# Graph layers on eight cores: first loads whole, row sums divided out as per-partition scales, steps reordered

## The diff under test

The first group's x and W1 are each loaded by one transfer instead of two halves on two queues: W1 stands second on the first queue, x second on the other. The transposed adjacency and x of groups 2 and 3 no longer share a semaphore. The division by the row sums is moved: with the hop's matrix called A and the row sums D, each product of D^-1 A is done as D^-1 (A D^-1) D. GpSimd multiplies the transposed adjacency by the inverse sums, which now lie along its partitions (`scaled_adjacency`); `scale_h` puts the row sums into the scale of the first operand; and the third hop and the last multiple are scaled back, graph by graph, with a scale per partition. `spread_inverse` and `normal_adjacency` are gone. The lists of all four engines are reordered; of them only the ends that matter here are shown.

```diff
-        both_in = [sem_of(f"both_in{k}") for k in (2, 3)]
-        x_in, at_in, loads_of = x_in + both_in, at_in + both_in, (1, 1, 2, 2)
+        x_in, at_in = ([sem_of(f"{n}_in{k}") for k in range(GROUPS)] for n in ("x", "at"))
...
-        row_sum, row_inv = (sb(n, [P, GROUPS, G]) for n in ("row_sum", "row_inv"))
+        row_sum, row_inv, h_scale, h0_scale = (sb(n, [P, GROUPS, G]) for n in (
+            "row_sum", "row_inv", "h_scale", "h0_scale"))
...
-        def normal_at(k):
-            return factor_points[:, :, k].rearrange("p f s n -> p f (s n)")
-
-        def in_halves(ap):
-            return ap.rearrange("p (f s) n -> p f (s n)", f=2)
+        def by_pair(ap):
+            return ap.rearrange("p (f s) n -> p f s n", f=2)
...
             sp.dma_start(tile("at", 0), w["at"][0]).then_inc(at_in[0], 16)
-            sp.dma_start(tile("x_rows", 0)[:, own(0)], w["x"][0][:, own(0)]).then_inc(x_in[0], 16)
-            sp.dma_start(w1t[:, 0:H0 // 2], w["w1t"][:, 0:H0 // 2]).then_inc(w1t_in, 16)
+            sp.dma_start(w1t, w["w1t"]).then_inc(w1t_in, 16)
             load_graphs(1)
...
-                pe.wait_ge(x_in[k], 16 * (2, 1, 2, 2)[k])
+                pe.wait_ge(x_in[k], 16)
...
-            def spread_inverse(k):
-                until(pe, "tz", k)
-                pe.wait_ge(sem["row_inv"], 2 * (k + 1))
-                for g in range(G):
-                    last = pe.transpose(bank_b(k)[:, g, :], row_inv[:, k, g:g + 1].to_broadcast([P, P]), ident[:])
-                last.then_inc(sem["inv_ps"], 1)
-
             def y1_t(k):
-                until(pe, "at_n", k)
                 until(pe, "y1", k)
...
             def hop(k, n):
                 until(pe, ("ht", "t2", "t1")[n - 1], k)
+                if n == 1:
+                    until(pe, "at_n", k)
...
-            keep_clock(3, 0); keep_clock(3, 1); neighbours(0); set_gram(0); keep_clock(3, 2); set_w1(0)
-            set_gram_b(0); gram(0); neighbours(1); keep_clock(3, 3); keep_clock(3, 4); square_sums(0); neighbours(2)
-            neighbours(3); gram(1); set_prop(0); spread_rms(0); hidden(0, 0); gram(2); square_sums(1)
...
+            keep_clock(3, 0); keep_clock(3, 1); keep_clock(3, 2); keep_clock(3, 3); keep_clock(3, 4); neighbours(0)
+            set_gram(0); set_w1(0); set_gram_b(0); keep_clock(3, 5); gram(0); neighbours(1); square_sums(0)
+            neighbours(2); hidden(0, 0); gram(1); neighbours(3); spread_rms(0); hidden(1, 0); square_sums(1)
...
-            gate_conv(1, Z_GATE); odd_taps(2, 0); spread_inverse(0); spread_inverse(1); odd_taps(2, 1); distances(2)
-            y1_t(0); gate_nmp(1, N_GATE); gate_conv(1, N_GATE); odd_taps(3, 0); odd_taps(3, 1); gather(2)
...
-            gate_x(3, R_GATE); gate_nmp(3, R_GATE); gate_conv(3, R_GATE); gate_x(3, Z_GATE); gate_nmp(3, Z_GATE)
-            gate_conv(3, Z_GATE); gate_nmp(3, N_GATE); gate_conv(3, N_GATE); spread_inverse(3); hop(2, 1)
-            gather3(0); gather3(1); y1_t(3); hop(2, 2); prop_in(3); hop(2, 3); hop(3, 1); hidden3(0, 1)
-            hidden3(0, 0); hop(3, 2); down3(0, 0); hop(3, 3); down3(0, 1); hidden3(1, 0); gather3(2); hidden3(1, 1)
...
+            gate_conv(3, Z_GATE); gate_nmp(3, N_GATE); gate_conv(3, N_GATE); prop_in(2); gather3(0); hop(2, 1)
+            y1_t(3); prop_in(3); hop(2, 2); gather3(1); hop(2, 3); hop(3, 1); hidden3(0, 1); hidden3(0, 0); hop(3, 2)
+            hidden3(1, 0); hop(3, 3); hidden3(1, 1); down3(0, 0); down3(0, 1); gather3(2); down3(1, 0); down3(1, 1)
...
             act.dma_start(cols_ident[:], w["cols_ident"]).then_inc(cols_in, 16)
-            act.dma_start(tile("x_rows", 0)[:, own(1)], w["x"][0][:, own(1)]).then_inc(x_in[0], 16)
-            act.dma_start(w1t[:, H0 // 2:], w["w1t"][:, H0 // 2:]).then_inc(w1t_in, 16)
+            act.dma_start(tile("x_rows", 0), w["x"][0]).then_inc(x_in[0], 16)
...
-                    nc.scalar.activation(to, tile("ht", k), ACT.Identity, bias=column("prop_b"),
-                                         scale=column("prop_k", 0)).then_inc(sem["w0h"], 1)
+                    act.wait_ge(sem["row_inv"], 3 * (k + 1))
+                    for g in range(G):
+                        last = nc.scalar.activation(to[:, g, :], tile("ht", k)[:, g, :], ACT.Identity,
+                                                    bias=column("prop_b"), scale=h0_scale[:, k, g:g + 1])
+                    last.then_inc(sem["w0h"], 1)
...
-            def normal_adjacency(k):
-                until(dve, "inv_ps", k)
-                dve.wait_ge(at_in[k], 16 * loads_of[k])
-                V.tensor_tensor(normal_at(k), in_halves(bank_b(k)), in_halves(tile("at", k)), ALU.mult
-                                ).then_inc(sem["at_n"], 1)
+            def scale_h(k):
+                until(dve, "r1", k)
+                dve.wait_ge(sem["row_inv"], 3 * (k + 1))
+                V.tensor_tensor(h_scale[:, k], rstd[1][:, k], row_sum[:, k], ALU.mult).then_inc(sem["h_scale"], 1)
 
             def scaled_h(k):
                 until(dve, "in_ps", k)
-                until(dve, "r1", k)
-                V.tensor_tensor(tile("ht", k), bank_a(k), rstd[1][:, k].unsqueeze(2).to_broadcast([P, G, P]), ALU.mult
+                until(dve, "h_scale", k)
+                V.tensor_tensor(tile("ht", k), bank_a(k), h_scale[:, k].unsqueeze(2).to_broadcast([P, G, P]), ALU.mult
...
+                elif n == 2:
+                    V.tensor_tensor(to, psum, tile("w1h", k), ALU.add).then_inc(sem["t1"], 1)
                 else:
-                    V.tensor_tensor(to, psum, tile(("w1h", "w0h")[n - 2], k), ALU.add
-                                    ).then_inc(sem[("t1", "prop")[n - 2]], 1)
+                    for g in range(G):
+                        last = V.scalar_tensor_tensor(out=to[:, g, :], in0=psum[:, g, :],
+                                                      scalar=row_inv[:, k, g:g + 1], in1=tile("w0h", k)[:, g, :],
+                                                      op0=ALU.mult, op1=ALU.add)
+                    last.then_inc(sem["prop"], 1)
 
...
             def row_inverse(k):
                 until(dve, "row_sum", k)
                 V.tensor_scalar(row_sum[:, k], row_sum[:, k], ROW_SUM_EPS, None, ALU.add).then_inc(sem["row_inv"], 1)
-                dve.wait_ge(sem["row_inv"], 2 * k + 1)
+                dve.wait_ge(sem["row_inv"], 3 * k + 1)
                 V.reciprocal(row_inv[:, k], row_sum[:, k]).then_inc(sem["row_inv"], 1)
+                dve.wait_ge(sem["row_inv"], 3 * k + 2)
+                V.tensor_scalar(h0_scale[:, k], row_inv[:, k], column("prop_k", 0), None, ALU.mult
+                                ).then_inc(sem["row_inv"], 1)
...
-            set_bn(0); add_eps(1); add_eps(2); add_eps(3); rms(0); rms(1); rms(2); rms(3); x_bias(0); x_bias(1)
...
+            def scaled_adjacency(k):
+                until(pool, "left", k)
+                until(pool, "right_own", k)
+                pool.wait_ge(sem["row_inv"], 3 * (k + 1))
+                pool.wait_ge(at_in[k], 16)
+                Q.tensor_tensor(factor_points[:, :, k], by_pair(tile("at", k)), by_pair(
+                    row_inv[:, k].unsqueeze(2).to_broadcast([P, G, P])), ALU.mult).then_inc(sem["at_n"], 1)
...
+            add_eps(1); add_eps(2); set_bn(0); add_eps(3); rms(0); set_pads(0); rms(1); rms(2); rms(3); x_bias(0)
+            x_bias(1); norm(0, 0); norm(1, 0); x_bias(2); shifted_x1(0); x_bias(3); norm(2, 0); add_odd(0); norm(3, 0)
+            edge_weights(0); scaled_adjacency(0); shifted_x1(1); shifted_x1(2); add_odd(1); edge_weights(1)
```

More of the change, by code:

```diff
@@ L560, in set_gram @@
             def set_gram(k):
-                pe.wait_ge(w1t_in, 32)
+                pe.wait_ge(w1t_in, 16)
                 for c in range(H0):
@@ L603, in _ @@
[L603 to L607, removed]
@@ L628, in _ @@
-            keep_clock_late(0, 2); keep_clock_late(1, 0); keep_clock_late(1, 1); keep_clock_late(1, 2)
+            keep_clock(3, 0); keep_clock(3, 1); keep_clock(3, 2); keep_clock(3, 3); keep_clock(3, 4); neighbours(0)
+            set_gram(0); set_w1(0); set_gram_b(0); keep_clock(3, 5); gram(0); neighbours(1); square_sums(0)
+            neighbours(2); hidden(0, 0); gram(1); neighbours(3); spread_rms(0); hidden(1, 0); square_sums(1)
+            set_prop(0); hidden(0, 1); gram(2); gram(3); hidden(0, 2); square_sums(2); spread_rms(1); hidden(0, 3)
@@ new lines, in _ @@
+            hidden(2, 0); hidden(1, 1); spread_rms(2); square_sums(3); hidden(1, 2); hidden(3, 0); hidden(2, 1)
+            hidden(1, 3); down(0, 0); spread_rms(3); hidden(2, 2); down(0, 1); hidden(3, 1); down(1, 0); down(1, 1)
+            down(0, 2); down(0, 3); down(1, 2); hidden(3, 2); down(1, 3); down(2, 0); hidden(2, 3); down(2, 1)
+            down(2, 2); x1_t(0); down(3, 0); hidden(3, 3); down(3, 1); conv1(0); down(3, 2); x1_t(1); down(2, 3)
+            messages(0); down(3, 3); codes(0); codes(1); conv1(1); odd_taps(0, 0); odd_taps(0, 1); messages(1)
@@ new lines, in _ @@
```

(50 more changed lines are left out.)

101 lines of the change are left out of this document (32 added, 69 removed).

## What the kernel has to compute

```
x = layernorm(x + L0(x, adj))   # adj @ x, W1 (128x512), rms norm, silu, W2
x = layernorm(x + L1(x, adj))   # two convolutions, exp(-distance) messages, gated unit
x = layernorm(x + L2(x, adj))
x = layernorm(x + L3(x, adj))   # adj @ x, W1 (128x256), relu, W2

def L2(h, adj):
    h_trans = einsum('bni,oi->bno', h, W)
    row_sum = adj.sum(axis=2, keepdims=True) + 1e-9
    adj_norm = adj / row_sum
    curr = h_trans
    out = conv_w[0] * curr
    for k in range(1, 4):
        curr = einsum('bnm,bmo->bno', adj_norm, curr)
        out = out + conv_w[k] * curr
    out = out + conv_b[0]
    return where(out >= 0, out, 0.2 * out)
```

## The kernel as it stood

| what | before |
|---|---|
| time, median of 3 (range) | 173.28 us (172.9 to 173.3) |
| profiled execution, span of the slowest core | 169.3 us (cores 168.6 to 169.3) |
| TensorE matmul busy | 163.7 us, 97% |
| VectorE busy | 125.9 us, 74% |
| ScalarE busy | 101.5 us, 60% |
| GpSimd busy | 69.0 us, 41% |
| chain that ended last, by engine | PE 83%, DMA 5%, DVE 4%, ACT 3% |

### Profiler output for the unedited kernel

One profiled execution on the slowest core, in us unless ns is written; L12 is line 12 of the kernel. 1 busy time (PEld: TensorE's weight loads), 2 busy tenths in 40 slices (PEclk: granted clock), 3 DMA queues, 4 the chain that ended last, 5 costly groups with the idle time before them and its releaser, 6 DMA issues.

```text
span 169.3 us, 3425 instructions; the slowest of 8 cores (168.6 to 169.3 us)
## 1 busy us (share of the span) xinstructions
PE 163.7 (97%) x1214; PEld 151.2 (89%) x1214; DVE 125.9 (74%) x372; ACT 101.5 (60%) x212; POOL 69.0 (41%) x71
## 2 busy tenths in 40 slices
PE   7898999999999999999999999999999998999992
PEld 7898888989999999999889999998999887898992
DVE  0267999998988976116397488573998889899892
ACT  3145759999884754573846640499213586945762
POOL 1265069991420620742003191212589234348231
DMA  6799922100000000000000000000000000000113
GB/s 152 189 290 329 278 95 66 54 12 0 0 4 0 0 4 2 0 4 0 0 0 0 4 2 0 4 0 2 2 4 0 0 0 0 4 0 0 60 70 124
DMA packets 5057, 7.42 MB, mean 44 GB/s; under 512 B 688, under 2 KB 2736, under 8 KB 5040
## 3 DMA queue, kind: packets, MB, share of 16 engines
q1 hardware_dynamic: 4320, 6.72, 13.2%
q10 hardware_dynamic: 720, 0.48, 1.0%
HBM read 6.15 MB, written 1.05 MB: 43 GB/s over the span
## 4 chain that ended last, share of the span: by engine, by line
PE 83%; DMA 5%; DVE 4%; ACT 3%; SPq 2%; issue 1%; POOL 1%; ACTq 0%; DVEq 0%
PE banks L225 17%; PE banks L226 16%; PE banks L227 16%; PE banks L231 12%; PE banks L338 9%; DMA work<-in_x 5%; PE banks L541 3%; PE banks L383 2%; PE banks L366 1%; PE banks L348 1%; PE banks L322 1%; ACT work L760 1%; SPq L252 1%; PE banks L315 1%; PE banks L475 1%; PE banks L482 1%
## 5 line engine op out<-in xcount | busy, mean ns | idle before, releaser
L1310 POOL TENSOR_TENSOR rstd<-ve,minus_half 128x4 f32<-128x4 f32 x15 | 16.0, 1069 | 26.4 <-DVE ve L922 26.0
L236 ACT ACTIVATE halves<-banks 128x512 fp32r<-128x512 f32 (+1 forms) x17 | 9.5, 572 | 12.6 <-PE banks L231 11.0
L338 PEld LDWEIGHTS banks<-w,work 128*128 128x128 f32 x128 | 15.2, 192 | 0.7 <-issue 0.2
L338 PE MATMUL banks<-w,work 128*128 128x128 f32 x128 | 15.7, 276 | 0.0
L225 PE MATMUL banks<-halves,wt_hi 128*128 128x512 f32 x36 | 14.7, 410 | 0.0
L227 PE MATMUL banks<-halves,wt_lo 128*128 128x512 f32 x36 | 14.1, 391 | 0.0
L226 PE MATMUL banks<-halves,wt_hi 128*128 128x512 f32 x36 | 14.0, 390 | 0.0
L1342 POOL TENSOR_TENSOR work<-work 128x512 f32<-128x512 f32 x4 | 5.1, 1283 | 21.3 <-ACT work L708 21.3
L231 PEld LDWEIGHTS banks<-work,factor_points 128*128 128x128 f32 x96 | 11.9, 191 | 1.8 <-DVE work L1079 0.9
L231 PE MATMUL banks<-work,factor_points 128*128 128x128 f32 x96 | 12.9, 279 | 0.5 <-ACT work L760 0.4
L1348 POOL TENSOR_TENSOR work<-work 128x512 f32<-128x512 f32 x4 | 5.1, 1282 | 17.6 <-ACT work L743 17.6
(11 more groups left out here) (215 smaller groups left out, 517.9 us busy)
## 6 DMA issues: line engine op xcount, KB each, us to landing
work<-in_at SPq DMA_DIRECT2D x4, 256.0 KB, 7.0
ad<-in_ad SPq DMA_DIRECT2D x4, 256.0 KB, 6.6
work<-in_x SPq DMA_DIRECT2D x3, 256.0 KB, 7.7
out<-work SPq DMA_DIRECT2D x3, 256.0 KB, 2.2
factor_points<-in_even_taps SPq DMA_DIRECT2D x1, 576.0 KB, 8.5
work<-in_odd_taps SPq DMA_DIRECT2D x1, 512.0 KB, 9.5
work<-in_products_ih SPq DMA_DIRECT2D x1, 384.0 KB, 9.1
w<-in_w SPq DMA_DIRECT2D x1, 256.0 KB, 8.8
```

The source lines that it names most:

```text
L236: return nc.scalar.activation(to, from_, ACT.Copy)
L338: last = pe.matmul(bank_b(k)[:, g, :], tile(("hn0", "hn1", "hn2", "hn3")[c], k)[:, g, :], w2[:, c, :], start=(c == 0 and g == 0), stop=(c ...
L1310: return Q.tensor_tensor(to, base, minus_half[:], ALU.pow)
```

## Expected

The prediction took TensorE's matmul rate to bound the kernel: 173.3 - 1.5 (transposes) - 0.7 (loads) + 0.4 (VectorE in the last hops) = 171.5 us, a little more from the y1 transposes, so 171.3 us, range 169.5 to 173.3.

## Timing with the edit

Change in run time: +3.7%.

| what | before | after |
|---|---|---|
| time, median of 4 | 173.19 us (172.9 to 173.3) | 179.53 us (178.94 to 179.98) |
| ratio, 95% interval | | 1.0367 (1.0344 to 1.039) |
| span of the slowest core in the profile | 169.3 us | 177.7 us (cores 176.9 to 177.7) |
| TensorE matmul busy | 163.7 us | 165.3 us |
| VectorE busy | 125.9 us | 137.6 us |

What follows compares the result with a forecast made beforehand.

Steps and rivals of the forecast that it cites:

- TensorE's rate bounds the kernel, and deleting 16 transposes is worth 1.5 us: From about 15 us to the last gates TensorE work counts; the spread's 16 transposes take 1.78 us, counted as 1.5 us.
- the whole loads and the own semaphores are worth 0.7 us: At the loads: TensorE's 0.6 us wait for W1 goes and GpSimd's 1.27 us addition is hidden, together 0.7 us.
- the pieces of the third hop give back 0.4 us: In the last group's hops: extra VectorE issues and ScalarE's multiple in four pieces give back about 0.4 us of VectorE time.
- the product with the adjacency moves to GpSimd, off the chain: VectorE loses four 0.68 us products; the product moves to GpSimd, off the chain.
- reordering counts as zero: The reordering of the engines' lists was counted as zero in the sum.
- The way named to the other side: Five keep-busy steps delay the first product up to 1.6 us, VectorE never catches up: 174.0 us; slower by over 0.3%: 0.13.

## Looking back

### Why the prediction was wrong

The forecast was 171.3 us, faster, with a range of 169.5 to 173.3 us. Measured were 179.5 us against 173.2 us, slower by 3.7%.

**The main cause.** The new order of the engines' lists made VectorE instructions that take all their inputs from SBUF start while GpSimd was working on a whole tile, and such an instruction stood still until GpSimd's was over. This happened on the path to TensorE. On the slowest core of the kernel after 21 VectorE instructions took 15.3 us longer in all than the shortest of their kind, before 8 took 3.3 us, and TensorE's waits rose from 1.6 to 8.4 us. With every whole-tile operation of GpSimd cut to 4 columns, the changed kernel took 168.9 us and the kernel before, cut in the same way, 170.6 us: without the collisions the changed kernel is the faster one. That pair also shortens GpSimd's own steps, but the kernel after had waited for only one of these, for 1.2 us. Two additions of GpSimd moved into such a place in the old kernel, with nothing shortened, cost 1.9 us (171.5 to 173.3 us).

The Trainium skill, page "SBUF — State Buffer", section "Who interferes with whom", has this as a pair of ports shared by VectorE and GpSimd, taken by one instruction as a whole while the other fully blocks, and counts VectorE instructions with two SBUF inputs and the two-port modes of tensor_scalar among those that contend. By that rule a 128x4 scale behind a 1.3 us addition lasts as long as the addition, and the traces agree: 1.18 us behind 1.28 us. They do not agree for every GpSimd instruction: behind GpSimd's powers of 128x4 elements, which read SBUF too and last 1.0 us, none of 223 such VectorE instructions took longer.

**That TensorE's rate bounds the kernel, and deleting 16 transposes is worth 1.5 us.** TensorE did bound the kernel before, and the deletion worked as far as the last gate of group 3, which came 1.3 us earlier (1.0 us in the median of the cores) with the new arithmetic in the old order. Behind it the last group's chain decides, and there the gain was lost and more: that kernel took 172.2 us against 171.0 us. 0.8 us went in one small scale of VectorE held up behind a GpSimd addition, 0.4 us in the pieces of that group's third hop; the rest was not traced to a step. So time saved on TensorE ahead of the last gate did not reach the end. (The prediction put two thirds of the transposes into full stretches; it was three quarters, at 92 and 123 us.) With GpSimd's whole-tile steps shortened in both kernels the changed one was 1.7 us faster, close to the 1.78 us of the transposes; as the two also differ in order and loads, that does not show that the deletion alone was worth it.

**That the whole loads and the own semaphores are worth 0.7 us.** They were worth nothing: 171.0 us with and without (ratio 0.9995). Both waits did vanish from the trace. But the wait for W1 stood on only one of the eight cores of the kernel before, and a first product 1.1 us later on another of its cores left that core's last product where it was. A wait at the start of a full stretch was taken for a delay of the end.

**That the pieces of the third hop give back 0.4 us.** This was right for the last group: its third hop took VectorE 1.12 us in place of 0.69 us, and TensorE lost 0.4 us there, measured with the new arithmetic in the old order and one GpSimd step moved out of the way of the scale. That kernel took 171.8 us against 171.5 us.

**That the product with the adjacency moves to GpSimd, off the chain.** This step was wrong. GpSimd has slack (busy for 40% of the span), but its work is not free for VectorE: near 141 us the scaled product of group 3 held up VectorE's step for the gate of that group (1.53 us in place of 0.69 us), and GpSimd's addition of eps ahead of it had held up the mean's scale (1.31 us for two of 0.15 us).

**That reordering counts as zero.** This is the step that failed most: no reason was given for the zero. The new order with the old arithmetic took 179.0 us against 171.5 us, 4.3% more, with 12.5 us of held-up VectorE instructions. It had put GpSimd's additions of the bias to x beside the setting up of the first convolution's weights (1.27 and 1.26 us in place of 0.41 and 0.29 us) and among the first norms (2.36 us in place of 0.59 us). With those four additions cut to 4 columns the changed kernel took 175.8 us (ratio 1.028 to before), and its span fell by 4.1 us. Which lists of the order place the later collisions was not tried one by one.

**The way named to the other side.** It was a first product up to 1.6 us later, and VectorE never catching up, at 174.0 us. The product was 1.7 us later (8.45 against 6.75 us on one core), but on that core TensorE had started 76 matmuls, those of ones left out, by 20 us, against 72 in the kernel before, and 175 against 167 by 35 us. And the changed kernel with GpSimd's steps shortened had its first product on that core later still, at 9.3 us, and was the fastest of all, at 168.9 us. The direction named was right, its reason was not: VectorE fell behind because it was held up by GpSimd.

### What to carry to other kernels

When a step is moved to GpSimd, or GpSimd's list is reordered, look at what VectorE runs at that moment: give GpSimd its whole tiles while VectorE reads PSUM, and do not put one right behind a small GpSimd result that VectorE waits for and uses from SBUF. An unchanged VectorE instruction whose mean grew between two profiles (here 206 to 338 ns at 128x4) is the sign to look for. Price a deletion at the stretch where its time would reach the end, and price a reordering by the overlaps it makes, not at zero.

### What the runs showed of the hardware that was not expected

- Over the 8 cores of the kernels before and after, 510 VectorE instructions with a PSUM input started with over 0.3 us of a GpSimd instruction of at least 0.9 us still to come; none was stretched by more than 0.03 us. Nor were 406 statistics instructions (the two batch-norm forms) from SBUF, beyond 0.05 us. Of 409 tensor_tensor, tensor_scalar and scalar_tensor_tensor with all tensors in SBUF, 174 were stretched by over 0.12 us, by up to 1.11 us.
- Which of the 409 were stretched goes by what GpSimd was running. Behind its tensor_tensor on 128x512 or 128x256 elements it was 174 of 178; the four others were a tensor_scalar on 128x1. Behind its powers of 128x4 elements, which last 1.0 us, it was none of 223, the same VectorE steps among them, and none of 8 behind a tensor_scalar of GpSimd that fills the pads. So the length of the GpSimd instruction is not enough to tell; that the powers use SBUF for only a small part of their time is a guess that no run here tests.
- It goes both ways. Near 93.9 us of the kernel after a GpSimd product of 128x512 elements that started while a VectorE instruction from SBUF was running took 1.74 us, where the shortest one of its kind took 1.26 us.
- A small VectorE instruction is held up as long as a large one: 128x2 elements took 1.12 and 1.22 us behind an addition of GpSimd.
- The loss repeats within a chain: between two norms VectorE had 1.18 and 2.36 us for what takes 0.15 and 0.59 us, as each piece met the next GpSimd instruction.
